# Mixture of experts on Trainium2: a dense sorted token list in SBUF, scattered outputs, and block columns addressed by a TensorE register

### What is the reference?

```python
h = _ln(x, ln1_g, ln1_b).reshape(T, D)               # T = 1040, D = 128
logits = (h @ Wr) @ codebook.T / TEMP                # E = 64
vals, idx = top_k(softmax(logits), 2)
w = vals / sum(vals); combine[t, idx] = w
eh = silu(einsum('td,edf->tef', h, W1) + b1)         # DFF = 512
eo = einsum('tef,efd->ted', eh, W2) + b2
moe = einsum('te,ted->td', combine, eo)
shared = (silu(h @ Ws1 + bs1) @ Ws2 + bs2) * 0.25
hmoe = moe + shared
f = silu(_ln(hmoe) @ Wf1 + bf1) @ Wf2 + bf2
return x + hmoe + f
```

### Which lines change?

The sorted list becomes dense: the 2080 pairs stand one behind another without empty places. They are gathered once, in 17 chunks of up to 128 rows, transposed once, and kept in SBUF as one wide tile. A block is the 128 columns that begin at its expert's offset; the offset is read from SBUF into a register of TensorE, and the moving operand of the first product is addressed by it. The weights of an expert are one 512 KB load into a ring of eight slots. A second table, built during the first blocks, gives each block place its row in an output of 2080 rows (or none), and GpSimd scatters each block there. The tail loads the rows by plain DMAs. The clearing is dropped. The shared expert's output and the bias product stand behind the loop. The first 16 blocks are written out ahead of the loop, which is unrolled by 8, and the second product follows the first by two blocks.

The core of the diff:

```diff
-U = 4
+U = 8
+PEEL = 2
+TABLE_AT = 7
+RING = 4
...
-            sp.wait_ge(s["zero"], 1)
-            sp.dma_start(yrow_dram.rearrange("(n p) d -> p n d", p=CAP), spread(zeros[:, :], 1, NOUT)).then_inc(s["y_clear"], 16)
...
+            def load(j, at):
+                e = sp.value_load(bexp[0:1, at], min_val=0, max_val=E1 - 1)
+                sp.dma_start(ring[j], a["experts_w"][bass.ds(e, 1)].rearrange("o p f -> (o p) f")).then_inc(s[f"w_in{j}"], 16)
+
+            for j in range(U):
+                load(j, slice(j, j + 1))
...
+            for b in range(U, PEEL * U):
+                sp.wait_ge(s["y_ps"], b + 1)
+                load(b % U, slice(b, b + 1))
+            with sp.Fori(PEEL, n_trips) as it:
                 for j in range(U):
-                    sp.wait_ge(s["h_ps"], it * U + (j - U + 1))
+                    sp.wait_ge(s["y_ps"], it * U + (j + 1))
                     sp.sem_inc(s["sp_rd"], 1)
-                    e = expert(bass.ds(it * U + j, 1))
-                    load_first(j, e)
-                    sp.wait_ge(s["y_ps"], it * U + (j - U + 2))
-                    load_second(j, e)
...
+            for c, (lo, hi) in enumerate(TAIL):
+                for k in range(2):
+                    for g, end, r in even(lo, hi):
+                        src = yrow_dram[k * N + 128 * g:k * N + 128 * (end - 1) + r].rearrange("(g p) d -> p g d", p=r)
+                        sp.dma_start(yl[0:r, k * NG + g:k * NG + end, :], src).then_inc(s[f"yl_in{c}"], 16)
...
+            def turn(c):
+
+                n = min(128, 2 * N - 128 * c)
+                pe.wait_ge(s[f"g_in{c % RING}"], 16 * (c // RING + 1))
+                tr(PS[:, 4 + c % RING, 0:n], xg[0:n, c, :], ident[0:n, 0:n]).then_inc(s["t_ps"], 1)
+
+            def first(j, at):
+
+                begin = pe.value_load(offs[0:1, at], min_val=0, max_val=2 * N - 1)
+                for c in range(4):
+                    last = mm(PS[:, j % RING, c * CAP:(c + 1) * CAP], ring[j][:, c * 128:(c + 1) * 128],
+                              xTs[:, bass.ds(begin, CAP)], start=True, stop=True)
+                last.then_inc(s["h_ps"], 1)
...
+            with pe.Fori(PEEL, pe_trips) as it:
+                for j in range(U):
+                    pe.wait_ge(s[f"w_in{j}"], it * 16 + 16)
+                    first(j, bass.ds(it * U + j, 1))
+                    pe.wait_ge(s["hss"], it * U + (j - 1 + RING))
+                    pe.wait_ge(s["ysbs"], it * U + (j - 1))
+                    second((j - 2) % U)
...
+            def one_hot(j, row, block, n, ident_of):
+
+                v.tensor_scalar(row[:, j, :], iot16[:, :], slot[:, 3, j:j + 1], None, ALU.is_equal)
+                return v.tensor_scalar(block[:, j, 0:n], iot16[:, 0:n], slot[:, 2, j:j + 1], ident_of[:, j:j + 1], ALU.is_equal, ALU.mult)
+
+            places(1)
+            dve.wait_ge(s["ids"], 1)
+            for j in range(NJ):
+                one_hot(j, ohA, ohB, NCH, token).then_inc(s["tabs_in"], 1)
...
+            def extra(b):
+
+                if b < 6:
+                    for j in range(3 * b, 3 * b + 3):
+                        one_hot(j, ohP, ohQ, NCOL, signed).then_inc(s["ohps"], 1)
...
+            def scatter(j, index):
+                pool.indirect_dma_start(out=yrow_dram, out_offset=bass.IndirectOffsetOnAxis(ap=index, axis=0),
+                                        in_=ysb[:, j, :], in_offset=None,
+                                        bounds_check=last_y, oob_is_err=False).then_inc(s[f"yr_out{j % RING}"], 16)
...
-            for part, (lo, hi) in enumerate(LOADS):
-                for g in range(lo, hi):
-                    for q in (g, NG + g):
-                        r = rows(g)
-                        pool.indirect_dma_start(out=yl[0:r, q, :], out_offset=None, in_=yrow_dram,
-                                                in_offset=bass.IndirectOffsetOnAxis(ap=yix[0:r, q:q + 1], axis=0),
-                                                bounds_check=last_y, oob_is_err=False).then_inc(s[f"yl_in{part}"], 16)
```

More of the change, by code:

```diff
@@ L31 @@
 E1, F1, FS = 64, 512, 256
-SH_SPLIT = 4
 SH_EARLY = 5
@@ L139, in packed @@
     moe = [f["L1_ffn_Ws1"], second(f["L1_ffn_Ws2"]).reshape(128, -1), wide(f["L1_ffn_bs2"]), wide(f["L1_ffn_bf2"])]
-    rest = ("L1_ffn_W1", "L1_ffn_Wf1")
+    experts_w = np.concatenate([f["L1_ffn_W1"], second(f["L1_ffn_W2"]).reshape(E1, 128, -1)], 2)
+    rest = ("L1_ffn_Wf1",)
     return {
@@ L152, in packed @@
         "L0_ffn_W2": second(f["L0_ffn_W2"]).transpose(1, 0, 2, 3),
-        "L1_ffn_W2": second(f["L1_ffn_W2"]).reshape(E1, 128, -1),
+        "experts_w": experts_w,
         "L1_ffn_Wf2": second(f["L1_ffn_Wf2"]),
@@ L288, in build @@
         cmb, cmbT = carve(sq, [[NG, E1]])[0], sd
[L289 to L298, removed]
+        sprod, ohAf, ohBf, ohPf, ohQf, hs = carve(R1, [[2, NG * E1], [NJ * CAP // 2], [NJ * 32 // 2], [NJ * CAP // 2],
+                                                    [NJ * NCOL // 2], [RING, 4 * CAP]])
+        ohA = ohAf.bitcast(F16).rearrange("p (j a) -> p j a", j=NJ)
+        ohB = ohBf.bitcast(F16).rearrange("p (j a) -> p j a", j=NJ)
+        ohP = ohPf.bitcast(F16).rearrange("p (j a) -> p j a", j=NJ)
+        ohQ = ohQf.bitcast(F16).rearrange("p (j a) -> p j a", j=NJ)
+        slot = sb("slot", [128, 4, NJ])
+        iot16 = sb("iot16", [128, 128], F16)
+        ids = sb("ids", [128, 3, NG])
+        token, signed = ids[:, 0:2, :].rearrange("p k g -> p (k g)"), ids[:, 1:3, :].rearrange("p k g -> p (k g)")
+        tabd, tabp = sb("tabd", [128, NCH], U32), sb("tabp", [128, NCOL], U32)
+        tabf = carve(xn, [[NCOL]] * 3)
+        bexp, trips, offs = sb("bexp", [1, NCOL], I32), sb("trips", [1, 2], I32), sb("offs", [1, NCOL], I32)
         b1blk = sb("b1blk", [128, 4, NCOL])
         zeros = sb("zeros", [128, D])
-        w1r, w2r, hs = carve(R3, [[U, F1], [U, 4 * D], [U, 4 * CAP]])
-        hpre, xg, xsr, ysb = carve(R5, [[U, 4 * CAP], [U, D], [U, CAP], [U, D]])
-        ixg = sb("ixg", [128, U], U32)
+        ring = carve(R3, [[F1 + 4 * D]] * 7)
+        last_slot, hpre, ysb = carve(R5, [[F1 + 4 * D], [RING, 4 * CAP], [U, D]])
+        ring = ring + [last_slot]
+        xg, = carve(R4[:, 2 * NI * D:], [[NCH, D]])
+        xTs, = carve(R2[:, 9664:], [[2 * N + CAP]])
+        ixs = sb("ixs", [128, U], U32)
         yl, xf, fs = carve(R2[:, 2048:], [[NJ, D], [NG, D], [4, N]])
@@ L395, in _ @@
                 sp.dma_start(resg[0:rows(full), full, :], rrow_dram[128 * full:N]).then_inc(s["rr_in"], 16)
[L398 to L414, removed]
-                load_first(j, e)
-                if j == U - 1:
-                    sp.wait_ge(s["y_ps"], 1)
-                load_second(j, e)
-            with sp.Fori(1, n_trips) as it:
+            for b in range(U, PEEL * U):
+                sp.wait_ge(s["y_ps"], b + 1)
+                load(b % U, slice(b, b + 1))
+            with sp.Fori(PEEL, n_trips) as it:
                 for j in range(U):
-                    sp.wait_ge(s["h_ps"], it * U + (j - U + 1))
+                    sp.wait_ge(s["y_ps"], it * U + (j + 1))
                     sp.sem_inc(s["sp_rd"], 1)
-                    e = expert(bass.ds(it * U + j, 1))
-                    load_first(j, e)
-                    sp.wait_ge(s["y_ps"], it * U + (j - U + 2))
-                    load_second(j, e)
+                    load(j, bass.ds(it * U + j, 1))
+            sp.wait_ge(s["cmbs"], 1)
+            for q in range(RING):
+                sp.wait_ge(s[f"yr_out{q}"], n_trips * (16 * U // RING))
+                sp.sem_inc(s["sp_rd"], 1)
+            for c, (lo, hi) in enumerate(TAIL):
[3 more added lines that the diff above has]
+                        sp.dma_start(yl[0:r, k * NG + g:k * NG + end, :], src).then_inc(s[f"yl_in{c}"], 16)
             result = out.rearrange("b t d -> (b t) d")
@@ L708, in _, with behind @@
                     pe.wait_ge(s["nblks"], 1)
-                    mm(PS[0:E1, 3, 500:501], cst[0:E1, C_TRI:C_TRI + E1], esm[:, 1:2], start=True, stop=True)
+                    mm(PS[0:E1, 3, 500:502], cst[0:E1, C_TRI:C_TRI + E1], esm[:, 1:3], start=True, stop=True)
                     mm(PS[0:1, 3, 508:509], esm[:, 1:2], vec(V_ONE, E1), start=True, stop=True).then_inc(s["cnt_ps"], 1)
-            mm(head, nblk_b[:, :], spread(tri_cap[:, :], 1, 8), start=False, stop=True, skip_group_check=True)
-            mm(tail, nblk_b[:, :], tri_cap[:, :], start=False, stop=True, skip_group_check=True).then_inc(s["slt_ps"], 1)
+            def behind(weights, columns):
+                mm(head, weights[:, :], spread(columns[:, :], 1, 8), start=False, stop=True, skip_group_check=True)
+                return mm(tail, weights[:, :], columns[:, :], start=False, stop=True, skip_group_check=True)
+            behind(nblk_b, tri_cap)
+            behind(pad_b, tri_dn).then_inc(s["slt_ps"], 1)
+            pe.wait_ge(s["obks"], 1)
+            mm(PS[0:1, 3, 400:400 + NCOL], vec(V_E, E1), obk[:, 1, :], start=True, stop=True)
```

(270 more changed lines are left out.)

139 lines of the change are left out of this document (47 added, 92 removed).

### What does the profiler show before the change?

How to read it: one execution, slowest core, us unless ns; L and a number is a source line. 1 busy time by engine, 2 the same in 40 slices (tenths; PEclk the granted TensorE clock), 3 DMA queues, 4 the chain that set the end, 5 groups by cost and what they waited for, 6 DMA issues and landing times.

```text
span 315.0 us, 5964 instructions
## 1 busy us (share of the span) xinstructions
PE 277.8 (88%) x1729; PEld 236.2 (75%) x1730; DVE 184.8 (59%) x471; ACT 118.9 (38%) x266; POOL 147.6 (47%) x202
## 2 busy tenths in 40 slices
PE   8959777756998999968999999999999998998746
PEld 8837455545887954655877999999999998887635
DVE  2795797269497345787933555555555556068630
ACT  4343836720754261233211343443434334016431
POOL 0650110999970000495035555555666662477600
PEclk9977977985999999987965999999999999999978
DMA  7999300000000000022272899999999994111010
GB/s 275 403 331 331 96 0 0 2 0 1 0 0 2 0 2 1 0 63 68 73 226 84 229 321 316 297 313 323 323 292 311 305 322 137 42 50 52 27 33 18
DMA packets 40249, 44.66 MB, mean 142 GB/s; under 512 B 4399, under 2 KB 26022, under 8 KB 39978
## 3 DMA queue, kind: packets, MB, share of 16 engines
q1 hardware_dynamic: 30394, 38.03, 37.2%
q10 hardware_dynamic: 7632, 4.29, 4.5%
q0 software_dynamic: 2208, 2.15, 2.6%
HBM read 36.33 MB, written 10.38 MB: 148 GB/s over the span
## 4 chain that ended last, share of the span: by engine, by line
PE 51%; DVE 19%; POOL 10%; issue 9%; DMA 5%; ACT 5%; SPq 1%; POOLq 0%; DVEq 0%; ACTq 0%
PE PS L783 8%; PE PS L761 8%; PE PS L442 6%; POOL R L1605 5%; POOL R L1573 3%; DMA R<-in_L_ffn_W 3%; DVE kern L1234 2%; DMA R<-moe_rows,ixg 2%; PE PS L453 2%; PE PS L717 1%; PE PS L632 1%; PE PS L470 1%; PE PS L821 1%; PE PS L644 1%; PE PS L829 1%
## 5 line engine op out<-in xcount | busy, mean ns | idle before, releaser
L1573 POOL DMA_INDIRECT R<-moe_rows,ixg x51 | 52.3, 1026 | 38.7 <-POOL ixg L1589 23.6
L1024 ACT ACTIVATE R<-R 128x512 f32<-128x512 f32 x48 | 30.3, 630 | 65.2 <-DVE R L1393 65.2
L783 PE MATMUL PS<-R 128*128 128x128 f32 x384 | 53.7, 284 | 1.2 <-DMA R<-in_L_ffn_W 0.6
L1393 DVE TENSOR_TENSOR R<-PS,b1blk 128x512 f32<-128x512 f32 x48 | 33.2, 691 | 36.5 <-PE PS L783 35.1
L761 PE MATMUL PS<-R 128*128 128x128 f32 x392 | 52.7, 278 | 0.8 <-ACT R L1024 0.8
L783 PEld LDWEIGHTS PS<-R 128*128 128x128 f32 x384 | 48.1, 197 | 3.7 <-issue 3.1
L761 PEld LDWEIGHTS PS<-R 128*128 128x128 f32 x392 | 48.6, 195 | 1.0 <-issue 1.0
L442 PE MATMUL PS<-cst 128*128 128x256 f32 x130 | 34.1, 418 | 0.4 <-ACT R L1016 0.4
L442 PEld LDWEIGHTS PS<-cst 128*128 128x128 f32 x130 | 27.1, 211 | 5.2 <-ACT R L1016 0.6
L1384 DVE TENSOR_SCALAR R<-PS,small 128x128 f32<-128x128 f32 x49 | 20.0, 410 | 9.0 <-PE PS L756 2.5
L1605 POOL DMA_INDIRECT R<-moe_out_rows,yix x18 | 17.7, 985 | 12.3 <-DMA moe_out_rows<-R 7.1
(11 more groups left out here) (317 smaller groups left out, 521.5 us busy)
## 6 DMA issues: line engine op xcount, KB each, us to landing
R<-in_L_ffn_W SPq DMA_DIRECT2D x96, 256.0 KB
moe_out_rows<-zeros SPq DMA_DIRECT2D x1, 5440.0 KB, 29.6
moe_out_rows<-R ACTq DMA_DIRECT2D x49, 64.0 KB
R<-in_L_ffn_W SPq DMA_DIRECT2D x2, 1024.0 KB, 11.4
R<-in_patches SPq DMA_DIRECT2D x2, 512.0 KB, 6.4
R<-moe_rows,ixg POOLq DMA_INDIRECT x51
cst<-in_constants SPq DMA_DIRECT2D x1, 725.0 KB, 8.6
moe_rows<-R SPq DMA_DIRECT2D x1, 520.0 KB
```

Source lines behind the costliest of these rows:

```text
L783: last = mm(PS[:, j, c * CAP:(c + 1) * CAP], w1r[:, j, c * 128:(c + 1) * 128], xsr[:, j, :], start=True, stop=True)
L1024: nc.scalar.activation(hs[:, j, :], hpre[:, j, :], ACT.Silu).then_inc(s["hss"], 1)
L1393: v.tensor_tensor(hpre[:, j, :].rearrange("p (c q) -> p c q", c=4), PS[:, j, :].rearrange("p (c q) -> p c q", c=4), bias, ALU.add).then_in ...
L1573: pool.indirect_dma_start(out=xg[:, j, :], out_offset=None, in_=xrow_dram, in_offset=bass.IndirectOffsetOnAxis(ap=ixg[:, j:j + 1], axis=0) ...
```

### What were the times without the change?

| what | us |
|---|---|
| median of 3 runs (313.03 to 314.07) | 314.05 |
| the profiled execution, its time | 316.93 |
| its span in the profile | 315.0 |
| TensorE matmul / weight load busy | 277.8 / 236.2 |
| VectorE / ScalarE / GpSimd busy | 184.8 / 118.9 / 147.6 |
| one-hot table product ahead of the loop (18 products, start 157.38) | 3.43 |
| shared expert's output (36 products, two pieces) | 1.78 + 2.52 |
| transposes of the weights of the bias product (9) | 2.01 |
| bias product (16 of its 18 instructions shown) | 3.72 |
| last chunk on VectorE, from combining at 295.09 to 301.35 | 6.3 |

### What was expected?

TensorE, DMA and GpSimd were taken to hold the loop about equally, VectorE's normalisation the tail. Blocks ending at 263.5, plus 10.5, 20 and 13.6, gave 307.6 us of span against 315.0; forecast time 306.5 us, range 297 to 314.

### Did it help?

Change in run time: +3.2%.

The changed kernel takes 324.03 us (median of 3 runs, 323.28 to 324.06) against 314.05: ratio 1.0321, 95% interval 1.0282 to 1.036. It is slower. The profiled execution spans 321.5 us, 6.5 more than before; the one profiled before was a long one (316.93 us), so the traces show about 3 us less than the 10 between the medians. Some executions fall into a slower state of the chip, and all times and ratios here leave those out.

A forecast was written before the change was run, and what follows sets the result against it.

The forecast's parts named there:

- the 16 peeled blocks at 2.1 us: First 16 blocks, written out ahead of the loop: 2.1 us each, 34 us together.
- the 307.6 us of span that I summed: Whole kernel: 263.5 to the loop's end, plus 10.5 moved work, 20 VectorE, 13.6 last step; 315.0 before.
- the start: First product of block 0: put at about 167 us, against 168.67 in the kernel before.
- The loop: Other 32 blocks: 1.78 us of products plus 0.12 for the register each, 61 us, and 1.5 to drain.
- The part behind the loop: Tail gathers become plain loads; moved products and eviction 10.5 us, VectorE's four normalisation steps 20, last step 13.6.
- The way I named to the other side: Register load not hidden behind products: TensorE idle 0.5 us in each of 48 blocks, about 325 us; slower given 0.11.

### Why was the prediction wrong?

The forecast was 306.5 us, faster, with 297 to 314 as range; measured were 324.03, against 314.05 for the kernel before.

**The main cause.** The change costs 10 us because in the 16 blocks written out ahead of the loop TensorE has to wait, in each block from the fourth on, for the eviction of the second product that it issued just before. The next chunk's transpose needs that product's PSUM bank: with four banks in turn, a transpose one block ahead and a second product two blocks behind, the bank is wanted again in the very next block. The chain of one block is first product 1.17, bias 0.70, SiLU 0.63, the rest of the eviction, transpose 0.33 and register load about 0.53 us: 3.6 to 3.7 us instead of about 2. These 16 blocks take 57.17 us, against 33.93 for the first 16 before: 23.2 us lost, of which shorter stretches elsewhere give back 16.7. With two banks for the transposes alone and two for the second products, the waits set to match and everything else kept, the 16 blocks took 33.01 us and the kernel 299.0, 0.9463 of the kernel before.

**The step that failed: "the 16 peeled blocks at 2.1 us".** I priced them by their work, 34 us, and never followed the wait in front of the transpose through its count. Measured 57.17, 23.2 us more. As work the price was right: without the wait they took 33.01. Every other term came out lower than I had it, so that the 307.6 us of span that I summed, + 23.2, less 0.8 for the start, 2.6 for the loop and 5.9 behind it, give the 321.5 us measured. That is 13.9 us of the miss; the other 3.6 lie between span and time, since I put the time 1.1 us under my span and it was 2.5 over the measured one.

**The loop: right.** I gave the other 32 blocks and the drain 62.5 us; they took 59.87. With eight weight buffers no wait for weights is left in the trace of the loop, and without transposes a block takes 1.79 us, not 1.90. I added 0.12 us a block for the register, a price that no row showed; in the loop it costs nothing that shows.

**The part behind the loop: right in kind, too dear.** VectorE's four steps and the moved products do become the chain when the 18 gathers go, as I said. I gave 10.5 + 20 + 13.6 = 44.1 us and 38.23 were measured: 8.7 from the last second product to the first combining, 18.9 on VectorE, and 10.65 for the last step, whose products ran at a higher granted clock than before. In the three variants that were run (separate banks, the register read early, the eviction ahead of the SiLU) the chain leaves VectorE after the first of the four steps and goes on through TensorE's last products, and this part takes 39.4 to 39.6 us: the two paths are of nearly one length.

**The way I named to the other side: nearly the right time by luck, the wrong mechanism.** I said a register load that isn't hidden would idle TensorE 0.5 us in all 48 blocks and end at 325. The load does take about 0.53 us where TensorE stands still, but only ahead of the loop, and it stands still there for another reason. Reading the register ahead of the wait shortened the 16 blocks by 8.9 us and left the kernel at 315.89, level with the one before (315.9 there). With the bank wait gone, the gap vanished behind block 0 though the load hadn't been touched.

**Could other wiring have kept the shared banks?** Evicting ahead of the SiLU brought 315.63 and 314.58 us in two runs, against 315.9 for the kernel before, and a period of 3.26 us: it shortens the chain, but TensorE still waits for its latest product. The wait itself can't simply be dropped. The Trainium skill, "PSUM — Partial Sum Buffer", section "PSUM bank collisions raise a hardware error", says to guard PSUM by bank and quadrant (32 partitions), or simply by bank, and not by address: two engines in one bank and quadrant collide even in different columns. Transpose and second product stand in different columns of one bank here, and the changed kernel's trace shows each transpose start only after the eviction; no run here took the wait away alone. The skill's "Perfetto Trace Analysis", section "Matmuls", says to rotate matmul groups through different banks so that evictions overlap; the run with separate banks agrees, at 1.90 us a block with TensorE never idle. The changed kernel rotated through four banks as well, and still took 3.6 us a block.

### What carries over to other kernels?

Where two products share a ring of banks, count the blocks between a product and the reuse of its bank: ring size, less the lead of the one, less the lag of the other. Here that was 4 - 1 - 2 = 1, and each block waited for the product of the block before it; with two rings of two a bank came up again two blocks later, and no wait was left. Other counts weren't tried. A stretch written out ahead of a loop has waits of its own: price it by following each wait to the instruction that satisfies it, not by the rate of the loop.

### What did the runs show that was not expected?

Reading a column register on TensorE costs nothing that shows while products are queued ahead of it, and 0.39 to 0.62 us, most often 0.52 or 0.53, where the engine has run dry: the same instruction stands in both stretches of the changed kernel, with gaps ahead of 13 first products before the loop and none in the loop. Reading it ahead of the wait took the gap away.

The last products were quicker than before although nothing in them changed. What the diff does change, in lines that the excerpt leaves out, is the number of filler products ahead of them, whose results nobody reads: 10 instead of 34, and one more before the products that were moved. The first set of the last step took 2.10 us against 4.00 and the second 2.95 against 3.86. The granted clock was 1.00 (2.4 GHz) from 300 us to the end, against 0.77 on average from 300 to 315 us in the kernel before, a mean of both levels. TensorE was busy 7.84 us in the ten before 300 us, and 7.47 in the kernel before. Busy time by stretch (length, PE, PEld, DVE, ACT, POOL, PEclk, DMA, GB/s) and the first set of the last step, first in the changed kernel, then in the one before:

```profile
290.00:300.00 10.00, 7.84 (x40) 6.25 (x40) 8.86 (x40) 2.28 (x5) 1.45 (x2) 1.00 0.28 82
300.00:321.00 21.00, 16.32 (x105) 13.77 (x104) 11.29 (x56) 10.82 (x25) 1.85 (x3) 1.00 0.09 26
...
313.44 2.10 PE PS L847 x8
```

```profile
300.00:315.00 15.00, 8.44 (x35) 6.77 (x35) 2.66 (x13) 3.79 (x8) 0.00 (x0) 0.77 0.09 27
...
304.13 4.00 PE PS L821 x8
```

What kept the clock up there wasn't tried.
